# Sixteen of 32 images of a per-sample depthwise convolution as three f16 products instead of one fp32 product

**Profile.** The page is one execution under the profiler, slowest core; times in us unless marked ns, Lnnn a source line. Parts: engine busy times, 40 slices in busy tenths (PEclk is TensorE's granted clock), DMA queues, the critical chain, the costliest instruction groups (busy, mean ns, idle before and its releaser), DMA issues.

```text
span 4555.3 us, 119878 instructions
## 1 busy us (share of the span) xinstructions
PE 3886.2 (85%) x42978; PEld 3716.9 (82%) x42978; DVE 3443.2 (76%) x4865; ACT 1879.6 (41%) x4652; POOL 2539.8 (56%) x919
## 2 busy tenths in 40 slices
PE   0000489999999999999999999999999999999986
PEld 0000389999999999999999999999999999999985
DVE  8999677777777777777777777777777777777773
ACT  0000144544444454444444444444444444444432
POOL 1000386666666666666666666666666666666640
PEclk9999999999999999999999999999999999999998
DMA  9999336766666666666776666666766667666766
GB/s 398 428 428 428 139 90 143 167 159 162 152 162 157 159 154 162 161 160 152 165 165 157 161 154 166 158 158 151 165 158 158 153 164 165 157 162 152 163 144 155
DMA packets 667137, 830.25 MB, mean 182 GB/s; under 512 B 75600, under 2 KB 641584, under 8 KB 641872
## 3 DMA queue, kind: packets, MB, share of 16 engines
q1 hardware_dynamic: 666224, 820.69, 68.4%
q10 hardware_dynamic: 224, 0.70, 0.0%
HBM read 430.40 MB, written 202.03 MB: 139 GB/s over the span
## 4 chain that ended last, share of the span: by engine, by line
PE 72%; SPq 8%; DMA 3%; issue 3%; DVE 1%; ACT 1%; DVEq 0%; ACTq 0%
PE p L780 40%; PE p L822 24%; PE pt L790 6%; SPq L483 4%; DMA halo_top<-tile_lo 2%; DMA xt<-in_x_dram 2%; SPq L498 1%; PE pw L770 1%; SPq L475 1%; SPq L495 1%; ACT xt L535 0%; ACT tile_hi L558 0%; DVE tile_lo L711 0%; SPq L469 0%; DVE x1row L641 0%
## 5 line engine op out<-in xcount | busy, mean ns | idle before, releaser
L611 POOL TENSOR_TENSOR band<-mask,wrow 128x1548 f32<-128x1548 f32 x768 | 2461.1, 3206 | 1349.3 <-PE p L780 1330.0
L780 PE MATMUL p<-xt,band 128*128 128x127 f32 (+1 forms) x18432 | 2248.9, 279 | 15.4 <-ACT xt L535 8.3
L780 PEld LDWEIGHTS p<-xt,band 128*128 128x128 f32 x18432 | 2120.3, 192 | 23.1 <-ACT xt L535 11.9
L711 DVE TENSOR_TENSOR tile_lo<-pt,tile_hi 128x512 f16<-128x512 f32 x768 | 510.1, 687 | 804.1 <-ACT tile_hi L558 737.7
L822 PE MATMUL p<-taps_hi,tile_hi 128*128 128x192 f16 (+2 forms) x4224 | 1023.9, 247 | 84.8 <-DMA halo_top<-tile_lo 74.0
L535 ACT ACTIVATE xt<-xt,negmean 128x128 f32<-128x128 f32 x3072 | 937.2, 391 | 360.4 <-DMA xt<-in_x_dram 360.4
L558 ACT ACTIVATE tile_hi<-pt 128x512 f16<-128x512 f32 x768 | 444.4, 591 | 1431.3 <-PE pt L790 1430.9
L822 PE MATMUL p<-taps_lo,tile_hi 128*128 128x192 f16 (+2 forms) x4224 | 1020.4, 246 | 0.0
L822 PE MATMUL p<-taps_hi,tile_lo 128*128 128x192 f16 (+2 forms) x4224 | 982.4, 245 | 0.0
L650 DVE STREAM_TRANSPOSE strip<-x1row 128x1024 f32<-128x1024 f32 x384 | 877.2, 2284 | 0.0
L822 PE MATMUL p<-taps_bottom,halo_bottom 96*128 96x48 f16 (+2 forms) x4224 | 741.6, 186 | 0.0
(11 more groups left out here) (109 smaller groups left out, 1253.1 us busy)
## 6 DMA issues: line engine op xcount, KB each, us to landing
piece<-in_x_dram SPq DMA_DIRECT2D x96, 2048.0 KB, 22.1
xt<-in_x_dram SPq DMA_DIRECT2D x384, 512.0 KB, 5.2
out_dram<-strip SPq DMA_DIRECT2D x384, 512.0 KB, 7.3
halo_bottom<-tile_hi SPq DMA_DIRECT2D x768, 80.0 KB, 2.2
halo_top<-tile_hi SPq DMA_DIRECT2D x768, 80.0 KB, 2.1
halo_bottom<-tile_lo SPq DMA_DIRECT2D x384, 80.0 KB, 2.1
halo_top<-tile_lo SPq DMA_DIRECT2D x384, 80.0 KB, 2.1
taps_hi<-padded_taps SPq DMA_DIRECT2D x96, 124.0 KB
```

Of the source, the lines that this page charges most:

```text
L611: nc.gpsimd.tensor_tensor(band0[q % 2][:].rearrange("p n (a j) -> p n a j", j=K0), t["mask0"][:].rearrange("p (a j) -> p a j", j=K0).unsqu ...
L711: dve.tensor_tensor(tile_lo[:, tiles_of(f), 0:H], pt[f % 2][:], tile_hi[:, tiles_of(f), 0:H], ALU.subtract).then_inc(lo_done, 1)
L780: ins = nc.tensor.matmul(p0[q % 2][:, b, a:e], band0[q % 2][:, b * K0 + dx, 0:H], image[:, a + dx - 1:e + dx - 1], start=k == 0, stop=k == 2)
```

**Starting point.**

| what | before |
|---|---|
| time, median of 3 (lowest, highest) | 4552.64 us (4550.88, 4554.36) |
| profiled execution: its time, its span | 4557.05 us, 4555.3 us |
| TensorE matmul busy in the span | 3886.2 us (85%) |
| TensorE weight load busy (overlaps) | 3716.9 us (82%) |
| VectorE busy | 3443.2 us (76%) |
| GpSimd busy | 2539.8 us (56%) |
| ScalarE busy | 1879.6 us (41%) |
| TensorE busy from 540 to 3000 us | 2395.5 of 2460 us |
| VectorE, GpSimd, ScalarE busy there | 1833.6, 1618.4, 1155.3 us |
| granted TensorE clock there; mean of the run | 1.00; 0.992 |

**Task.**

```python
def _gn(v, G=32, eps=1e-5):
    ...
    return ((g - m) / jnp.sqrt(s + eps)).reshape(v.shape)
# layer 0: 3x3 taps of each sample and channel, from the pooled normalised input
pooled = jnp.mean(x, axis=(2, 3))
h1 = pooled @ w1.T
h1 = (h1 - running_mean) * jax.lax.rsqrt(running_var + BN_EPS) * gamma + beta
wdyn = jax.nn.sigmoid(h1) @ w2.T + b2
...
x = x + _L0_conv_ref(_gn(x), ...)      # 3x3, per-sample taps, plus bias
x = x + _L1_conv_ref(_gn(x), L1_conv_diff_metric)   # 9x9, taps shared by the samples
```

**Patch.** Images 0 to 15 (chunks 0 and 1 of 4, named SPLIT = 2) go through the first convolution as three f16 products, high x high, high x low and low x high; images 16 to 31 stay in fp32. ScalarE now scales the pixels as it centres them, and writes the f16 high part of a chunk with one more operation; VectorE writes the low part. The taps of the 16 images are split into f16 halves that lie in one 32-bit word, and GpSimd's masking multiplication takes the words as fp32 as before, so a half of a band is read with a stride of two elements. VectorE's evacuation multiplies by one factor that undoes the scales. The tables of the statistics (and w2rot) no longer stay in SBUF for the main block: two go out to HBM, and every group's share is loaded back. The order of SyncE's loads and of ScalarE's work in a step is changed as shown.

```diff
+SPLIT = 2
 # statistics block, after the tables are made
+        sp.wait_ge(tables_ready, 1)
+        sp.dma_start(d["tables"], tables[:].rearrange("c i b -> c (i b)")).then_inc(tables_stored, 16)
+        sp.wait_ge(tables_ready, 2)
+        sp.dma_start(d["hidden"].rearrange("g c b -> c g b"), hidden[:]).then_inc(tables_stored, 16)
+        sp.wait_ge(tables_stored, 32)
...
+    x_hi = [sb(f"x_hi{k}", [H, XB, W], F16) for k in range(SPLIT)]
+    x_lo = [sb(f"x_lo{k}", [H, XB, W], F16) for k in range(SPLIT)]
-    band0 = [sb(f"band0_{i}", [H, QB * K0, W0]) for i in range(2)]
+    band0 = [sb(f"band0_{i}", [H, QB * K0, W0, 2], F16) for i in range(2)]
...
         def load(v, k):
-            need(sp, conv0_quad, QUADS * (v.u - 1) + XB // QB * (k + 1))
+            if k < SPLIT:
+                need(sp, x_low, SPLIT * (v.u - 1) + k + 1)
+            else:
+                need(sp, conv0_quad, QUADS * (v.u - 1) + XB // QB * (k + 1))
...
 # SyncE's step
+            if o.real and o.c == 0:
+                load_tables(o)
             if n.real:
                 load_taps(n)
+            if o.real:
+                for k in range(SPLIT):
+                    load(o, k)
             if a.real:
                 halo_copies(a, 2)
                 halo_copies(a, 3)
             if b.real:
                 store(b)
-            if o.real:
-                load(o, 0)
-                load(o, 1)
             if n.real:
                 halo_copies(n, 0)
-            if o.real:
-                load(o, 2)
-            if n.real:
                 halo_copies(n, 1)
             if o.real:
-                load(o, 3)
+                for k in range(SPLIT, XCHUNKS):
+                    load(o, k)
...
 # ScalarE
+        def high_x(v, k):
+            need(act, scaled[k], v.u + 1)
+            need(act, conv0_quad, QUADS * (v.u - 1) + XB // QB * (k + 1))
+            nc.scalar.activation(x_hi[k][:], xt[k][:], ACT.Copy).then_inc(x_high, 1)
...
                 normalise(n, 1)
+            if o.real:
+                scale_x(o, 0)
+                high_x(o, 0)
+            if n.real:
                 pair(n, 0, n)
             if w.real:
-                centre(w, 3)
+                scale_x(w, 3)
             if o.real:
-                centre(o, 0)
+                scale_x(o, 1)
+                high_x(o, 1)
             if n.real:
                 pair(n, 2, n)
-            if o.real:
-                centre(o, 1)
...
 # VectorE
-            dve.tensor_copy(wrow[v.slot][:], pw[:, 0:B * K0 * K0]).then_inc(wrow_copied, 1)
+            packed = SPLIT * XB * K0 * K0
+            hi, lo = (wrow[v.slot][:, 0:packed, part] for part in (HI, LO))
+            words = wrow[v.slot][:].rearrange("p n t -> p (n t)").bitcast(F32)
+            dve.tensor_copy(hi, pw[:, 0:packed]).then_inc(wrow_parts, 1)
+            dve.tensor_copy(words[:, packed:], pw[:, packed:B * K0 * K0]).then_inc(wrow_parts, 1)
+            need(dve, wrow_parts, 2 * (v.u + 1))
+            dve.tensor_tensor(lo, pw[:, 0:packed], hi, ALU.subtract).then_inc(wrow_copied, 1)
+
+        def low_x(v, k):
+            need(dve, x_high, SPLIT * v.u + k + 1)
+            dve.tensor_tensor(x_lo[k][:], xt[k][:], x_hi[k][:], ALU.subtract).then_inc(x_low, 1)
...
                 if i == 5 and o.real:
                     copy_wrow(o)
+                if i == 6 and o.real:
+                    set_level(o)
+                if i in (4, 6) and o.real:
+                    low_x(o, (i - 4) // 2)
...
 # TensorE, first convolution
+                for dx in (1, 0, 2):
+                    n = b * K0 + dx
+                    if chunk < SPLIT:
+                        hi, lo = (band0[q % 2][:, n, 0:H, part] for part in (HI, LO))
+                        work += [(dx, hi, x_hi[chunk]), (dx, hi, x_lo[chunk]), (dx, lo, x_hi[chunk])]
+                    else:
+                        work.append((dx, words[:, n, 0:H], xt[chunk]))
```

More of the change, by code:

```diff
@@ L79 @@
 SX = 2.0 ** 8
+W0_MAX = 2.0 ** 14
+TABLES = 3
+SPLIT = 2
 SW = 2.0 ** 16
@@ L108, in statistics_block @@
     gmean_q = sb("gmean_q", [H, B])
-    small = {n: sb(n, [C, B]) for n in ("gmean", "dev", "var", "vare", "sd", "rs", "t1", "t2", "pooled", "hlin", "hsig", "hm")}
+    small = {n: sb(n, [C, B]) for n in ("gmean", "dev", "vare", "sd", "rs", "t1", "t2", "pooled", "hlin", "hsig", "hm")}
     col = {n: sb(n, [C, 1]) for n in ("rve", "rsd", "rr", "c1", "c2", "bnscale")}
     same_group = sb("same_group", [H, H])
+    w2rot = sb("w2rot", [C, C * K0 * K0])
     to_group = sb("to_group", [H, C])
@@ L117, in statistics_block @@
     wide = sb("wide", [C, G, B])
+    hidden = sb("hidden_all", [C, G, B])
+    tables = sb("tables_all", [C, TABLES, B])
+    most = {n: sb("most_" + n, [C, 1]) for n in ("up", "down", "sd", "sum", "identity")}
+    limit = {n: sb("limit_" + n, [H, 1]) for n in ("bound", "r", "t")}
     ones = sb("ones", [C, H])
@@ L127, in statistics_block @@
     ps = ctx.enter_context(nc.psum_tensor("ps_small", [H, 512], F32))
+    pbound = ctx.enter_context(nc.psum_tensor("ps_bound", [H, 512], F32))
     pwide = ctx.enter_context(nc.psum_tensor("ps_wide", [H, 2, 512], F32))
@@ L139, in statistics_block @@
     act_done = sem("act_done")
+    tables_ready = sem("tables_ready")
+    tables_stored = sem("tables_stored")
     tap_consts = sem("tap_consts")
@@ L155, in _ @@
                          (first_of_group, d["first_of_group"]),
-                         *((t[n], d[n]) for n in ("biasb", "mask0", "classes", "w2rot", "average", "ident"))):
+                         (w2rot, d["w2rot"]), *((t[n], d[n]) for n in ("biasb", "mask0", "classes", "average", "ident"))):
             sp.dma_start(dst[:], src).then_inc(consts_loaded, 16)
@@ L177, in link @@
             dve.wait_ge(chain, count[0])
+        dve.wait_ge(consts_loaded, 16 * 12)
+        dve.tensor_reduce(most["up"][:], w2rot[:], AX.X, ALU.max)
+        link(dve.tensor_reduce(most["down"][:], w2rot[:], AX.X, ALU.min))
+        link(dve.tensor_scalar(most["down"][:], most["down"][:], -1.0, None, ALU.mult))
+        link(dve.tensor_tensor(most["up"][:], most["up"][:], most["down"][:], ALU.max))
         for b in range(B):
@@ L213, in _ @@
         dve.tensor_tensor(s["pooled"][:], s["dev"][:], s["rs"][:], ALU.mult).then_inc(to_psum, 1)
+        link(dve.tensor_tensor(s["t2"][:], s["vare"][:], s["rs"][:], ALU.mult))
+        link(dve.tensor_reduce(most["sd"][:], s["t2"][:], AX.X, ALU.max))
+        dve.tensor_tensor(most["sum"][:], most["sd"][:], most["up"][:], ALU.add).then_inc(to_psum, 1)
+        dve.tensor_scalar(tables[:, 0, :], s["rs"][:], SX, None, ALU.mult)
+        link(dve.tensor_tensor(s["t1"][:], s["gmean"][:], s["rs"][:], ALU.mult))
+        dve.tensor_scalar(tables[:, 1, :], s["t1"][:], -SX, None, ALU.mult)
+        dve.tensor_copy(tables[:, 2, :], s["gmean"][:]).then_inc(tables_ready, 1)
         dve.wait_ge(consts_loaded, 16 * 12)
@@ L227, in _ @@
                           ALU.subtract, ALU.mult).then_inc(to_act, 1)
+        dve.wait_ge(psum_ready, 4)
+        link(dve.tensor_copy(limit["bound"][:], pbound[:, 0:1]))
+        fog = first_of_group[:].unsqueeze(2).broadcast_to([C, G, B])
+        dve.tensor_tensor(wide[:], fog, s["t2"][:].unsqueeze(1).broadcast_to([C, G, B]), ALU.mult).then_inc(to_psum, 1)
+        link(dve.tensor_scalar(t["unscale"][:], limit["bound"][:], 1.0 / (SX * W0_MAX), None, ALU.mult))
+        link(dve.reciprocal(limit["r"][:], limit["bound"][:]))
@@ L228, in _ @@
+        for _ in range(2):
+            link(dve.tensor_tensor(limit["t"][:], limit["r"][:], limit["bound"][:], ALU.mult))
+            link(dve.tensor_scalar(limit["t"][:], limit["t"][:], -1.0, 2.0, ALU.mult, ALU.add))
+            link(dve.tensor_tensor(limit["r"][:], limit["r"][:], limit["t"][:], ALU.mult))
+        link(dve.tensor_scalar(limit["r"][:], limit["r"][:], W0_MAX, None, ALU.mult))
+        link(dve.tensor_tensor(most["identity"][:], bnvec[:, 6:7], limit["r"][0:C, :], ALU.mult))
         dve.wait_ge(act_done, 3)
@@ L229, in _ @@
         link(dve.tensor_scalar(s["hm"][:], s["hsig"][:], bnvec[:, 4:5], bnvec[:, 5:6], ALU.mult, ALU.add))
-        fog = first_of_group[:].unsqueeze(2).broadcast_to([C, G, B])
-        dve.tensor_tensor(wide[:], fog, s["gmean"][:].unsqueeze(1).broadcast_to([C, G, B]), ALU.mult).then_inc(to_psum, 1)
-        dve.wait_ge(psum_ready, 4)
+        link(dve.tensor_scalar(s["hm"][:], s["hm"][:], limit["r"][0:C, 0:1], None, ALU.mult))
+        dve.wait_ge(psum_ready, 5)
         pw = pwide[:].rearrange("p a n -> p (a n)")
-        link(dve.tensor_scalar(t["negmean"][:], pw, -1.0, None, ALU.mult))
@@ L237, in _ @@
[L237 to L242, removed]
+        dve.scalar_tensor_tensor(hidden[:], pw[0:C, :].rearrange("p (g b) -> p g b", b=B), most["identity"][:, 0:1],
+                                 s["hm"][:].unsqueeze(1).broadcast_to([C, G, B]), ALU.mult, ALU.add).then_inc(tables_ready, 1)
@@ L327, in _ @@
```

(110 more changed lines are left out.)

**After the run.** New time over old: 1.0911, so slower.

The changed kernel takes 4963.83 us (4956.19 to 4988.43) against 4551.76 us: ratio 1.0911, 95% interval 1.0893 to 1.0929. It is 412 us slower, where 167 us faster was forecast.

A forecast was written before the change was run, and what follows sets the result against it. TensorE was taken to bound the main block. From 4552.6 us, minus 238 for shorter quads, plus 60 for new TensorE waits and 10 for the tables' way to HBM and back, came 4385 us, range 4325 to 4490.

The forecast's parts named there:

- the loads ahead of the halo copies: SyncE's order, image loads before halo copies: among reasons for new TensorE waits, allowed 0.6 us a unit, 60 us.
- The bound: Main block, 540 to 3000 us: TensorE busy 97% at the full granted clock, the chain almost alone through its matmuls.
- a saving on TensorE as a saving in time: First convolution, four of eight quads in f16: saves 0.62 us a quad, 2.5 us a unit, 238 us over 96 units.
- The price of an f16 quad: First convolution on TensorE: 36 matmuls of 128 columns at 0.06 us, 2.16 us a quad against 2.78 us.
- The feared dearness of weights read with a stride of two elements: f16 matmuls at 0.116 us each: 16.7 us a unit instead of 11.1, kernel about 5090 us; chance of slower overall 0.09.
- VectorE's addition: VectorE, each unit: two subtractions at 1.2 us and 0.5 us for split taps and level, 3 us on top of 31.
- The subtraction of 1024 columns: VectorE, two a unit: taken as 1.2 us each, from 0.687 us for 512 columns.
- VectorE's 34 us of a unit of 38.5 us: VectorE's load after the change: 34 us of a new unit of 38.5 us, still under TensorE, though uneven.
- the full granted clock: TensorE in the main block, 540 to 3000 us: busy 97% of the time at the full granted clock.

**Why the prediction was wrong.**

The kernel was forecast at 4385 us, in a range of 4325 to 4490; it takes 4963.8 us against 4551.8 before.

**The main cause is the order of SyncE's queue, which puts the halo copies too late.** The change issues the two early image loads (1 MB) ahead of the halo copies that TensorE needs for its third pair of banks; four tap loads that nobody needs until a step later stood ahead of them already. TensorE's waits for halos rise from 74.0 to 434.5 us, and behind such waits it runs at the lower clock for a while. With these halo copies put ahead of the two image loads, and nothing else moved, the kernel took 4829.1 us, 135 us less; with the tap loads put behind the halo copies as well, and nothing else changed, it took 4724.6 us: 239 of the 412 us. The forecast named the loads ahead of the halo copies as a risk and priced it, with all other waits, at 0.6 us a unit; the halo waits alone grew by 360 / 96 = 3.8 us a unit. It never followed the queue: in a turn read from its trace, the last image load, four tap loads and two image loads take 5.7 us before the first halo copy is issued, the sixth copy begins to be issued 3.9 us after the first, and it lands 3.0 us later. And TensorE, with two quads of 2.04 instead of 2.78 us in between, comes 1.5 us sooner to a deadline that was already tight (74.0 us of halo waits before).

**The 412 us are only part of the miss.** The kernel came out 579 us above the forecast. SyncE's order accounts for 239 of these; relieving VectorE on top of that (its subtraction for the low parts cut to 8 columns, its table of levels made by ScalarE) for another 140 (4724.6 to 4584.6 us). The last 200 us, from 4584.6 down to the forecast, no run took away.

**The bound moved, and the forecast kept it.** That TensorE is busy 97% of the time between 540 and 3000 us was true before the change, and its matmuls had 72% of the whole span's chain; SyncE's issuing had 8% already. The step that took a saving on TensorE as a saving in time was the wrong one: TensorE's f16 quads saved 284 us of its work, and taking only them back cost just 69 us (4963.8 to 5032.6 us). The profiles of these two kernels show where the rest went: with the f16 quads TensorE is idle 144 us more, 114 of them for halos (434.5 against 320.6 us), and its busy time falls by 228 us instead of 284, at a clock of 0.937 against 0.957.

**The price of an f16 quad was right.** 0.06 us a matmul and 2.16 us a quad were forecast, 2.04 us measured. The feared dearness of weights read with a stride of two elements, which was to make each matmul cost 0.116 us, did not come: their loads take 103 ns on the mean against 98 ns for contiguous f16 weights in the same kernel and 193 ns for fp32 weights, and the matmuls start 0.057 us apart. The Trainium skill, "TensorE: Matmul & The Clock Gate", section "Weight-path perf modes — Fast Weight Load (FWL) and DoubleRow", gives packed or strided reads for its fast weight load. The 103 against 98 ns agree.

**VectorE's addition was priced at 3 us a unit and came out at 5.1.** Measured: (3928.8 - 3443.2) / 96 = 5.1 us. The subtraction of 1024 columns takes 1.21 us when it runs freely, as forecast, but 1.8 us on the mean, and the level of 32 columns 1.6 us on the mean against 0.23 at the least, since both wait for GpSimd's bands. The trace of the kernel before held the sign: there a product of two single columns, which takes 0.16 us at the least, took 3.03 us at the median, and ended with a band (2005.03 against 2005.01 us):

```profile
2001.81 3.20 POOL L611 TENSOR_TENSOR band<-mask,wrow 128x1548 f32<-128x1548 f32 x1 [0.67 <-PE p L780]
...
2001.99 3.04 DVE L702 TENSOR_TENSOR columns<-columns 128x1 f32<-128x1 f32 x1
```

The forecast put no such wait on the new operations. With the halos in time, this was the second cause: cutting the low parts to 8 columns took the kernel from 4724.6 to 4596.6 us; moving the level to ScalarE gave 12 us more, about the spread of the runs. With the halos late both together were worth 55 us only (4963.8 to 4908.3 us), and the halo waits stayed, at 495.7 us: VectorE is not what made the halos late. The forecast put VectorE's 34 us of a unit of 38.5 us "still under TensorE". With the halos in time VectorE was 85% busy against TensorE's 79%, and had 21% of the chain.

**The clock was left out.** The forecast reckoned with the full granted clock. It fell from 0.992 to 0.937, after waits: a bank of 30 matmuls that takes 1.74 us took 3.08 us behind one. The matmuls' busy time is 186 us above what the shorter quads should leave (3788.6 against 3886.2 - 284). The f16 work is not what took the clock down to 0.937: with all f16 matmuls, the halos in time and VectorE relieved it was 0.973. Why it stays 0.02 under the kernel before is open.

**What stays open.** The kernel with the halos in time and VectorE relieved still takes 4584.6 us, 29 more than the kernel before beside it, although its quads are 284 us shorter and it leaves out most of the low parts. Its TensorE waits 138.5 us in 32 waits for ScalarE's normalising at a group's start (6.3 us before). In the trace VectorE's one-column operations of the group's scale stand ahead of it, two of them at 2.2 and 2.6 us on the mean; before only one was long, at 2.1 us. They wait for GpSimd's bands too: in one group the two end at 2014.87 and 2018.63 us, and the bands at 2014.84 and 2018.61 us. With VectorE relieved and the changed kernel's own queue order the same two took 0.24 and 0.16 us, and this wait of TensorE was 7.1 us. What the 138.5 us would be worth in time, no run shows. How the 128 us of the low parts divide is also not fully told: 60 us are matmul busy time, 24 halo waits, and 21 us waits for the group's mean and variance (59.4 to 37.9 us).

**What to carry to other kernels.**

When one engine is over 95% busy and gets faster, look at once for what arrives just in time for it now: write down the queue that feeds it, entry by entry, with issue times and landing, against the time at which the faster engine will want it. In an in-order DMA queue put the copy with the nearest deadline first, and loads that are needed a step later behind it. And price TensorE's waits above their length, since it came back from them at the lower clock here: the bank behind a wait of 3.7 us took 1.3 us longer than it does otherwise.

**What the runs showed of the hardware.**

Some of VectorE's operations wait for the end of a running GpSimd band: the low parts and the one-column products, which read two operands from SBUF, and the level, which reads a table and a column from it. A subtraction of eight columns took 0.20 us with GpSimd idle and up to 2.70 us otherwise; two that began inside a band ended 0.05 us after it (2041.78 against 2041.73, 2079.68 against 2079.63 us). Operations with one operand in PSUM, or with a single tensor in SBUF for statistics, do not show it. Over 768 of each, with VectorE relieved and the halos in time, the statistics of 512 columns took 754 ns at most, the high-low subtraction from PSUM 743 ns, the first convolution's evacuation 840 ns. Moving such an operation away can gain little, as the next one inherits the wait: with the level gone from VectorE, the subtraction behind it went from 723 to 1427 ns on the mean, and the kernel gained 12 us. The Trainium skill, "SBUF — State Buffer", section "SBUF: two separate sides", describes the ports shared by the two engines as "an **exclusive lock**, not a bandwidth split", which also holds for a VectorE operation with two SBUF inputs against a GpSimd operation that reads SBUF. These runs agree, with the 0.20 and up to 2.70 us.

A halo copy of SyncE takes 0.6 us to issue, six of them 3.8 us where nothing holds them up, and it takes 2.1 to 2.4 us (median) to land. In a turn of the changed kernel, right behind two image loads, the first two took 2.0 us to issue instead of 1.2, and the last 3.0 us to land. Whether the loads' bytes or only their place in the queue made these copies dearer, no run shows.
